# Thin attentions: order of scores, transposes and exponentials, and who copies the chunks

**Profile.** One profiled execution on the slowest core, in us unless ns is written; L12 is line 12 of the kernel. 1 busy time (PEld: TensorE's weight loads), 2 busy tenths in 40 slices (PEclk: granted clock), 3 DMA queues, 4 the chain that ended last, 5 costly groups with the idle time before them and its releaser, 6 DMA issues.

```text
span 2903.6 us, 95291 instructions
## 1 busy us (share of the span) xinstructions
PE 2739.9 (94%) x33408; PEld 2537.6 (87%) x33408; DVE 2185.1 (75%) x5304; ACT 2139.6 (74%) x8452; POOL 1340.1 (46%) x1480
## 2 busy tenths in 40 slices
PE   5999998888889999999999989999999999999998
PEld 5999987777778999988999889999889999899998
DVE  6877766767667787867887768777778787778776
ACT  4888866766666788867788758887578787578885
POOL 3545464534434544455545434444344444354442
PEclk9999997898789999999999999999999999999999
DMA  4000000001000000000000000000000000000000
GB/s 112 0 4 2 0 1 12 0 1 38 15 11 13 0 31 1 19 11 6 22 9 1 22 14 1 23 9 18 9 10 22 9 1 19 16 1 1 2 0 16
DMA packets 39465, 36.38 MB, mean 13 GB/s; under 512 B 13008, under 2 KB 33744, under 8 KB 39088
## 3 DMA queue, kind: packets, MB, share of 16 engines
q1 hardware_dynamic: 39216, 33.14, 4.3%
HBM read 32.09 MB, written 1.05 MB: 11 GB/s over the span
## 4 chain that ended last, share of the span: by engine, by line
PE 77%; issue 8%; DVE 7%; POOL 4%; ACT 2%; DVEq 1%; DMA 1%; SPq 0%; POOLq 0%; ACTq 0%
PE score_ps L1036 13%; PE pT_both L1061 12%; PE pT_both L1007 9%; PE pT_both L1051 8%; PE pT_both L1009 7%; PE pT_both L1008 7%; PE pT_both L1073 6%; PE score_ps L1073 5%; POOL probs L451 3%; PE score_ps L1007 2%; PE score_ps L1009 2%; PE score_ps L1008 2%; PE pT_both L1268 2%; ACT probs L562 2%; DVE hT L736 1%
## 5 line engine op out<-in xcount | busy, mean ns | idle before, releaser
L451 POOL TENSOR_TENSOR probs<-probs,rinv 128x480 f32<-128x480 f32 (+1 forms) x896 | 896.5, 1017 | 1123.5 <-DVE rinv L777 1114.7
L562 ACT ACTIVATE probs<-score_ps,negmax 128x128 f32<-128x128 f32 (+1 forms) x3584 | 1246.4, 400 | 114.1 <-DVE negmax L772 107.1
L562 ACT ACTIVATION_READ_ACCUMULATOR probs<-score_ps,negmax 128x1 f32 x3584 | 871.8, 243 | 0.0
L772 DVE TENSOR_REDUCE negmax<-score_ps 128x4 f32<-128x480 f32 (+1 forms) x896 | 541.9, 665 | 286.3 <-PE score_ps L1036 285.2
L572 ACT ACTIVATE pT<-pT_both 128x1024 f32<-128x1024 f32 (+1 forms) x448 | 438.8, 1022 | 314.2 <-PE pT_both L1051 305.9
L1036 PE MATMUL score_ps<-qkT 64*128 64x120 f32 (+3 forms) x7168 | 471.1, 290 | 5.0 <-ACT qkT L549 5.0
L1036 PEld LDWEIGHTS score_ps<-qkT 64*128 64x128 f32 (+1 forms) x7168 | 436.4, 200 | 9.8 <-ACT qkT L549 3.6
L1061 PE MATMUL pT_both<-pT,v_sb 120*64 120x128 f32 (+3 forms) x7168 | 431.4, 289 | 2.1 <-ACT pT L572 1.4
L1061 PEld LDWEIGHTS pT_both<-pT,v_sb 120*64 120x64 f32 (+3 forms) x7168 | 369.4, 138 | 34.3 <-issue 5.1
L1051 PE MATMUL pT_both<-ident,probs 64*120 64x64 f32 (+1 forms) x7168 | 283.3, 228 | 93.5 <-POOL probs L451 74.2
L782 DVE TENSOR_SCALAR qkT<-pT_both 128x512 f32<-128x512 f32 (+1 forms) x528 | 354.1, 675 | 15.8 <-PE pT_both L1009 13.2
(11 more groups left out here) (78 smaller groups left out, 4906.3 us busy)
## 6 DMA issues: line engine op xcount, KB each, us to landing
w_raw<-L_xattn_w_qkv SPq DMA_DIRECT2D x12, 512.0 KB, 4.7
w_raw<-L_xattn_w_kv SPq DMA_DIRECT2D x8, 384.0 KB, 5.4
wo_sb<-L_xattn_w_sa_o SPq DMA_DIRECT2D x8, 256.0 KB
w_raw<-L_xattn_w_q SPq DMA_DIRECT2D x4, 512.0 KB, 4.0
wo_sb<-L_xattn_w_ca_o SPq DMA_DIRECT2D x8, 256.0 KB
obias<-out_biases SPq DMA_DIRECT2D x1, 1408.0 KB, 13.2
w_raw<-L_xattn_Wq SPq DMA_DIRECT2D x2, 512.0 KB, 4.2
wo_sb<-L_xattn_Wo SPq DMA_DIRECT2D x4, 256.0 KB
```

The source lines that it names most:

```text
L451: nc.gpsimd.tensor_tensor(p, p, r, ALU.mult).then_inc(probs_ready, 1)
L562: e = nc.scalar.activation(probs[:, q % 4, h, 0:keys], score_ps[q % 4][:, h, 0:keys], ACT.Exp, bias=negmax[:, q % 4, h:h + 1], accum_out=s ...
L772: nc.vector.tensor_reduce(negmax[:, q % 4, :], score_ps[q % 4][:, :, 0:keys], AX.X, ALU.max, negate=True).then_inc(negmax_ready, 1)
```

**Old kernel.**

| what | before |
|---|---|
| median of 3 runs | 2911.79 us (2902.28 to 2913.71) |
| profiled execution, its own time | 2905.39 us |
| span of its profile | 2903.6 us |
| TensorE matmul busy | 2739.9 us, 94% |
| VectorE busy | 2185.1 us, 75% |
| ScalarE busy | 2139.6 us, 74% |
| GpSimd busy | 1340.1 us, 46% |
| mean granted TensorE clock | 0.965 |

**Task.**

```python
def _attn(x, ctx, wq, wk, wv, wo, bo, num_heads):      # second network: H = 128, 16 heads, hd = 8
    q = (x @ wq).reshape(B, T, num_heads, hd)
    k = (ctx @ wk).reshape(B, S, num_heads, hd)
    v = (ctx @ wv).reshape(B, S, num_heads, hd)
    p = softmax(einsum('bthd,bshd->bhts', q, k) / sqrt(hd))
    return einsum('bhts,bshd->bthd', p, v).reshape(B, T, E) @ wo + bo
...
x = _attn(_ln(x, n1_g, n1_b), _ln(x, n1_g, n1_b), sq_w, sk_w, sv_w, so_w, so_b, 16) + x
x = _ffn(_ln(x, n2_g, n2_b), f1_w1, f1_b1, f1_w2, f1_b2) + x
x = _attn(_ln(x, n3_g, n3_b), context, cq_w, ck_w, cv_w, co_w, co_b, 16) + x
x = _ffn(_ln(x, n4_g, n4_b), f2_w1, f2_b1, f2_w2, f2_b2) + x
```

**Patch.** In thin attentions VectorE copies all four chunks; ScalarE copies the second part of v in place of VectorE. TensorE makes the scores of one pair ahead of each pair's transposes, with waits on the exponentials that free the score banks. ScalarE does one quad of exponentials between the two evacuations of a burst. VectorE's thin groups get a function of their own with another order of inverse sums. Before the first group of a thin attention the same copies move.

```diff
@@ -55,7 +55,7 @@
 
     def by_act(self, c, first=False):
 
-        return c in ((3,) if self.thin else (3, 5, 7) if first else (5, 6, 7))
+        return not self.thin and c in ((3, 5, 7) if first else (5, 6, 7))
 
     def qk_count(self, c, first=False):
 
@@ -71,7 +71,9 @@
         return self.qk_count(c, first) - (self.qk_count(same[-1], first) if same else 0)
 
     def qk_by_act(self, g):
-        return (self.number * NG + g) * ACT_QK
+        thin_before = len([s for s in FRONT if isinstance(s, Attention) and s.thin])
+        full = self.number if isinstance(self.number, int) and self.number < 2 else self.number - thin_before
+        return (full * NG + g) * ACT_QK
 
     def qk_by_dve(self, g):
         return (self.number * NG + g) * DVE_QK
@@ -581,10 +583,12 @@
                         evacuate_qk(a, 0, c, first_qk_bank(c), True)
 
                 nc.scalar.activation(warm[:, :], half[:, 0:1], ACT.Exp)
-                qk(3)
+                if not a.thin:
+                    qk(3)
                 exponentials(Q, 0, a.keys)
-                qk(5)
-                qk(7)
+                if not a.thin:
+                    qk(5)
+                    qk(7)
                 for q in range(1, 4):
                     exponentials(Q + q, q, a.keys)
 
@@ -595,8 +599,10 @@
                     on = isinstance(b, Attention)
 
                     evacuate_pT(Q, 0, a.keys)
+                    if a.thin:
+                        exponentials(Q + 4, 4, a.keys)
                     evacuate_pT(Q + 2, 2, a.keys)
-                    for q in range(4, 8):
+                    for q in range(5 if a.thin else 4, 8):
                         exponentials(Q + q, q, a.keys)
                     if on:
                         for c in range(b.chunks):
@@ -604,11 +610,15 @@
                                 evacuate_qk(b, g + 1 if b is a else 0, c, qk_bank(b, c))
 
                     evacuate_pT(Q + 4, 4, a.keys)
+                    if on and b.thin:
+                        exponentials(Q + 8, 8, b.keys)
                     evacuate_pT(Q + 6, 6, a.keys)
                     if on:
-                        for q in range(8, 12):
+                        for q in range(9 if b.thin else 8, 12):
                             exponentials(Q + q, q, b.keys)
-                        if not b.thin:
+                        if b.thin:
+                            evacuate_v(b, a.number * 32 + (g + 1) * 4 + 2, 2, free_ps[1])
+                        else:
                             evacuate_v(b, a.number * 32 + (g + 1) * 4 + 2, 2, free_ps[0])
                             evacuate_v(b, a.number * 32 + (g + 1) * 4 + 3, 3, free_ps[1])
                     else:
@@ -870,9 +882,16 @@
                     for q in range(4, 8):
                         row_max(Q + q, q, a.keys)
                     evacuate_out(a, n, 0)
+                    if a.thin:
+                        inverse_sum(Q + 4, 4)
                     evacuate_out(a, n + 1, 1)
                     if not on:
                         last_group(g, b, Q, n, update, stats)
+                        return
+                    if b.thin:
+                        thin_group(g, par, two_ahead, v_after, Q, n, update, stats)
+                        if last_pair and not last:
+                            split_w1(nxt)
                         return
                     qk(0)
                     inverse_sum(Q + 4, 4)
@@ -894,10 +913,7 @@
                     evacuate_out(a, n + 3, 3)
                     evacuate_v(b, v_after, 0, free_ps[0])
                     inverse_sum(Q + 8, 8)
-                    if b.thin:
-                        evacuate_v(b, v_after + 2, 2, free_ps[1])
-                    else:
-                        evacuate_v(b, v_after + 1, 1, free_ps[1])
+                    evacuate_v(b, v_after + 1, 1, free_ps[1])
                     inverse_sum(Q + 9, 9)
                     update(0, av_ps[0])
                     inverse_sum(Q + 10, 10)
@@ -910,8 +926,33 @@
                     update(1, flat(score_ps[3]))
                     stats(1)
 
+                def thin_group(g, par, two_ahead, v_after, Q, n, update, stats):
+                    inverse_sum(Q + 5, 5)
+                    for c in range(a.chunks):
+                        evacuate_qk(a, g + 1, c, qk_bank(a, c))
+                    inverse_sum(Q + 6, 6)
+                    inverse_sum(Q + 7, 7)
+
+                    for q in range(8, 12):
+                        row_max(Q + q, q, a.keys)
+                    normalise_rows(two_ahead[0], two_ahead[1], two_ahead[2])
+                    evacuate_out(a, n + 2, 2)
+                    inverse_sum(Q + 8, 8)
+                    evacuate_out(a, n + 3, 3)
+                    inverse_sum(Q + 9, 9)
+                    evacuate_v(a, v_after, 0, free_ps[0])
+                    update(0, av_ps[0])
+                    shape_hT(two_ahead[0], two_ahead[1], av_ps[1])
+                    inverse_sum(Q + 10, 10)
+                    stats(0)
+                    split_hT(two_ahead[0], two_ahead[1], par)
+                    inverse_sum(Q + 11, 11)
+                    update(1, flat(score_ps[3]))
+                    stats(1)
+
                 def last_group(g, f, Q, n, update, stats):
-                    inverse_sum(Q + 4, 4)
+                    if not a.thin:
+                        inverse_sum(Q + 4, 4)
                     take_hT(f.stage, 1, 1, free_ps[0])
                     inverse_sum(Q + 5, 5)
                     normalise_rows(f.stage, 2, 1)
@@ -1090,8 +1131,11 @@
                 n = a.number * 32
                 act_before, dve_before = a.qk_by_act(0), a.qk_by_dve(0)
 
-                pe.wait_ge(act_qk_ready, act_before + a.qk_count(3, True))
-                pe.wait_ge(dve_qk_ready, dve_before + a.qk_count(2, True))
+                if a.thin:
+                    pe.wait_ge(dve_qk_ready, dve_before + DVE_QK)
+                else:
+                    pe.wait_ge(act_qk_ready, act_before + a.qk_count(3, True))
+                    pe.wait_ge(dve_qk_ready, dve_before + a.qk_count(2, True))
                 scores(a, 0)
                 for c in range(4, a.chunks):
                     if c == 6:
@@ -1099,7 +1143,8 @@
                     if c == 7:
                         pe.wait_ge(dve_qk_ready, dve_before + a.qk_count(4, True))
                     chunk_of_qk(a, 0, c, first_qk_bank(c), True)
-                pe.wait_ge(act_qk_ready, act_before + ACT_QK)
+                if not a.thin:
+                    pe.wait_ge(act_qk_ready, act_before + ACT_QK)
                 pe.wait_ge(dve_qk_ready, dve_before + DVE_QK)
                 scores(a, 1)
                 if f is not None:
@@ -1123,11 +1168,20 @@
 
                     pe.wait_ge(v_ready, v_after)
                     pe.wait_ge(hT_affine, a.stage * NG + g + 2)
-                    transpose_probs(Q, 0, a.keys)
-                    transpose_probs(Q + 2, 2, a.keys)
-                    scores(a, 2)
-                    pe.wait_ge(y_taken, y_before + 1)
-                    scores(a, 3)
+                    if a.thin:
+                        pe.wait_ge(exp_ready, Q + 2)
+                        scores(a, 2)
+                        transpose_probs(Q, 0, a.keys)
+                        pe.wait_ge(exp_ready, Q + 4)
+                        pe.wait_ge(y_taken, y_before + 1)
+                        scores(a, 3)
+                        transpose_probs(Q + 2, 2, a.keys)
+                    else:
+                        transpose_probs(Q, 0, a.keys)
+                        transpose_probs(Q + 2, 2, a.keys)
+                        scores(a, 2)
+                        pe.wait_ge(y_taken, y_before + 1)
+                        scores(a, 3)
                     weigh_values(a, n, 0)
                     weigh_values(a, n + 1, 2)
                     if isinstance(b, FeedForward):
@@ -1163,13 +1217,20 @@
 
                     pe.wait_ge(outT_ready, n + 3)
                     pe.wait_ge(dve_qk_ready, dve_before + DVE_QK)
-                    transpose_probs(Q + 4, 4, a.keys)
-                    if not b.thin:
+                    if b.thin:
+                        pe.wait_ge(exp_ready, Q + 6)
+                        scores(b, 0)
+                        transpose_probs(Q + 4, 4, a.keys)
+                        pe.wait_ge(exp_ready, Q + 8)
+                        scores(b, 1)
+                        transpose_probs(Q + 6, 6, a.keys)
+                    else:
+                        transpose_probs(Q + 4, 4, a.keys)
                         pe.wait_ge(act_qk_ready, act_before + b.qk_count(5))
-                    transpose_probs(Q + 6, 6, a.keys)
-                    pe.wait_ge(act_qk_ready, act_before + ACT_QK)
-                    scores(b, 0)
-                    scores(b, 1)
+                        transpose_probs(Q + 6, 6, a.keys)
+                        pe.wait_ge(act_qk_ready, act_before + ACT_QK)
+                        scores(b, 0)
```

(1 more changed line is left out.)

**Forecast.** Both thin attentions were taken as bound by a loop through TensorE, ScalarE and VectorE. About 2.4 us lost in the first burst and 2.3 us won in the second made +0.1 us a group, +2 us in all: 2914 us, range 2882 to 2940.

**After the run.** The edit hardly moved the run time (+0.34%).

The changed kernel takes 2923.99 us, median of 10 runs (2900.45 to 2925.44); the kernel before takes 2911.55 us, median of 10 (2901.58 to 2913.71). The ratio is 1.0034, interval [1.0018, 1.0049]: slower by a third of a per cent.

A forecast was written before the change was run, and what follows sets the result against it.

The forecast's parts named there:

- What bounds it: Both thin attentions: a loop through TensorE, ScalarE and VectorE, not one engine; ScalarE's idle 6.8 us a group bounds any gain, 108 us.
- The cost in a group's first half, chunk products 2.4 us later: First burst: second weighing and chunk products wait for one quad of exponentials, at most 1.6 us, and an evacuation, 1.0 us.
- The gain in its second half, 2.3 us on ScalarE: Second burst: ScalarE loses its 0.7 us chunk copy and can fill waits, 3.5 us in all; about 2.3 us counted won.
- That chain of updates, statistics and splits remains, so the exponential comes no earlier: First burst: the first exponential still starts 6.35 us after VectorE began the row update, as in the kernel before.
- The way to faster: Thin groups: 1.5 us a group won, 2888 us, if VectorE's chain shortens or the clock rises; faster by over 0.5%: 0.30.
- The way to slower: Thin groups: chunk products no longer hide, TensorE's clock stays low; 1.4 us a group lost, 2934 us; slower by over 0.5%: 0.34.
- the forecast of no change: Whole kernel: +0.1 us a group, +2 us of 16 groups, 2914 us; within 0.5%: chance 0.36.

**Why the prediction was right, and which of its steps was not.**

**The main cause.** The time hardly moved because a gain and a loss of the two thin stages cancel: the self attention's seven groups took 15.0 us less, the cross attention's 28.2 us more. The loss is TensorE's clock. The new order made TensorE wait 2.7 to 3.4 us between the two weighings (the products of transposed probabilities with v) in the first half of five of the cross attention's seven groups, since the evacuation that the second one needs now stands behind a quad of exponentials and these behind the context split; the clock fell to half after each of these waits, it was 0.68 over the stage instead of 0.79, and the groups went from 22.8 to 26.9 us. TensorE did not idle more there, 25.8 us in all instead of 27.6; the same matmuls took 162.3 us instead of 132.4. Moving VectorE's context split out of that wait, and nothing else, gave 2885.8 us, ratio 0.9921 [0.9897, 0.9944]; filling the wait with useless matmuls gave 2892.5 us, although work was added. The self attention's gain hangs on the places of VectorE's inverse sums (below).

The page "TensorE: Matmul & The Clock Gate" of the Trainium skill, section "HAM oscillation — how this bites in real kernels", describes a loop in which a wait in every turn, there for a DMA, throttles TensorE again. This trace agrees, with a wait for ScalarE: in five groups the weighing takes 0.64 us before the wait and 1.08 us behind it, and these groups take 27.0 to 27.6 us.

**What bounds it: right in part.** The forecast called both stages a loop through TensorE, ScalarE and VectorE rather than one full engine. No engine is full: TensorE's matmuls fill 82 and 83% of the two stretches before, 81 and 86% after. But GpSimd was part of the loop. Before, TensorE waited 24.8 and 23.3 us of the two stretches for its multiplications; the new order took these waits away and put 16.5 and 18.9 us of waits for ScalarE's evacuations in their place. And waits are not the loop's whole price: the same 1,680 matmuls were busy for 120 us in one stage and 162 in the other, by the clock.

**The cost in a group's first half, chunk products 2.4 us later: right for its size.** The forecast counted one quad and one evacuation more between the first exponential and the chunk products (of its own figures, 1.6 + 1.0 is 2.6 us). Before, in the group that it read, these products began 0.6 us after that exponential (528.75 - 528.15); after, in a group of the cross attention, 727.98 - 724.52 = 3.5 us, so 2.9 us later. On average over seven groups it went from 1.4 to 3.3 us in the self attention and from 0.6 to 3.5 in the cross attention: 1.9 and 2.9 us later.

**The gain in its second half, 2.3 us on ScalarE: not measured by itself.** The two terms together were to make +0.1 us a group. With VectorE's inverse sums put back, all else changed, the self groups took 23.45 us against 23.34 before, again +0.1 us, but at a granted clock of 0.89 against 0.80. At nearly the same clock the groups differ: two of the kernel before, at 0.92, took 21.8 and 22.0 us, four with the inverse sums back, at 0.93, took 23.3 to 23.5. By these few groups the reordering cost an estimated 1.5 us each, which the higher clock made up, so that the sum fits looks like luck.

**"That chain of updates, statistics and splits remains, so the exponential comes no earlier": wrong, and the step that failed.** From the row update to the row maxima the self attention's chain went from 5.6 to 4.3 us on average (5.64 to 4.09 in two groups laid side by side) without an operation less, because the change also moved the inverse sums. They release GpSimd's multiplications. Before, three multiplications ran back to back over the statistics, and a fourth over the split; there the subtraction that splits h took 1.19 us and the copy of the moments 0.73. Now GpSimd starts two of them before the update, the third ends with the copy and the fourth starts after the split, and the two operations take 0.43 and 0.39 us. Putting the inverse sums back in the self attention alone gave 1.185 us again for the subtraction, 23.45 us for a group and 2937.7 us in all, 13.7 more than the changed kernel. The forecast read the inverse sums as reshuffled and priced them at nothing; they are the self stage's whole gain, about 2.2 us a group.

The page "SBUF — State Buffer" of the Trainium skill, section "Who interferes with whom", has a VectorE operation of two tensors in SBUF contend with GpSimd's reads. This trace agrees: the one subtraction takes 0.43 us alone and 1.19 us against a multiplication.

**The way to faster: named, and it came in the self attention.** The forecast gave 1.5 us a group to the case that VectorE's chain shortens or the clock rises. There both happened, the chain by 1.2 us and the clock from 0.80 to 0.96, and a group took 2.1 us less.

**The way to slower: named, but not the likely case.** The forecast named chunk products that no longer hide and a clock that stays low, for 1.4 us a group in 16 groups. It came in one stage only, and there for 26.9 - 22.8 = 4.1 us a group. The forecast treated the stages alike; it left out that only the cross attention has a context split, 0.7 to 1.7 us of it, ahead of the row maxima. The longer figure is itself new: with the work of the two engines shifted, GpSimd's split of weights falls on the context's subtraction in every second group, 1.47 us instead of 0.41.

So the forecast of no change held, 2914 us against 2924, by luck: neither of the two moves that cancelled was in its sum.

**What stays open.** With both evacuations of a group's first half side by side again the kernel took 2899.0 us; the cross groups fell to 23.5 us, but the clock only rose to 0.78, since TensorE then waited up to 1.9 us for VectorE's copies. Which of the remaining waits keeps it down there was not tried, and the longest wait does not settle it: in the kernel before the cross attention's waits were at most 1.5 us, 2.1 once, and its clock was 0.79. Nor was it tried why the self attention climbs out of the half clock it enters with, beyond its shorter wait of 1.2 to 1.8 us. Of the profiled difference 6.9 us lie outside the groups counted, 3.5 of them ahead of the self attention's first group and 2.7 between the two stretches.

**What to carry to other kernels.**

Where TensorE's granted clock is below full in a stage, look for an idle gap that every turn of the loop repeats, and do not price an order by the sum of the waits alone: here a sum 1.8 us smaller went with a stage 28 us longer, with a longest wait of 3.4 us instead of 1.5 (2.1 once). The longest gap is a warning and no measure, so the clock of a new order has to be read from a run. A busier TensorE can be the faster one. A small operation that releases another engine is part of the schedule: where it stands decides what the released work collides with. And stages that share code need their own sums when one of them has an operation more at the head of the loop.

**What the runs showed of the hardware.**

- Matmuls that serve nothing can make a kernel faster: 338 more in the cross attention, 26.7 us less, with the clock at 0.88 instead of 0.68.
- In the cross attention, with the context split moved, waits of 1.4 to 1.6 us between the weighings left TensorE at full clock in four groups in a row (20.4 to 20.6 us each); in the changed kernel waits of 2.7 to 3.4 us there were each followed by half clock. The length of the wait alone does not decide: in the kernel before waits of at most 1.5 us, 2.1 once, went with a clock of 0.79.
- The same subtraction on VectorE, 128 x 256 elements, takes 0.43 or 1.19 us, by whether GpSimd multiplies at the time, and that of the context, 96 x 240 elements, 0.41 or 1.47 us, by whether GpSimd splits weights. The copy of 128 x 2 elements takes 0.17 us alone, 0.39 when a multiplication ends 0.37 us after its start, and 0.73 when one ends 0.70 us after it.
